# Attention scores for the exponentials as two 64-row tiles of TensorE, in neighbouring banks

## The diff under test

The matmuls that fill `exp_ps` read only the 64 rows of `ks` and `qs` that belong to their head, instead of all 128. In the last two slots of a group the banks pair heads 0 and 2, and 1 and 3, instead of 0 and 1, and 2 and 3, so that each bank uses one half alone; the value matmuls read them accordingly. In odd slots the exponential scores now come after the maxima's scores, so that the exponential scores of slots 1 and 2, 3 and 4, and so on, and of slot 9 and the next group's slot 0, stand next to each other on PE, in different halves. The maxima's scores keep 128 rows; their second part in a bank no longer has the start flag.

```diff
+        def half(s):
+
+            return slice(64 * s, 64 * s + 64)
+
...
                     nc.tensor.matmul(bank[:, at:at + width], qs[par][:, p, i * P:width],
-                                     ks[par][:, p, s, 0:width], start=True, stop=False,
+                                     ks[par][:, p, s, 0:width], start=at == 0, stop=False,
                                      skip_group_check=True)
...
                 else:
-                    parts = [(2 * (k - 8), 2, 0), (2 * (k - 8) + 1, 2, 2 * P)]
+                    parts = [(k - 8, 2, 0), (k - 6, 2, 2 * P)]
                 for c, j, at in parts:
                     p, s = head(g, c)
                     last = nc.tensor.matmul(exp_ps[k % 2][:, at:at + T - j * P],
-                                            ks[par][:, p, s, j * P:(j + 1) * P],
-                                            qs[par][:, p, j * P:T], start=True, stop=True)
+                                            ks[par][half(s), p, s, j * P:(j + 1) * P],
+                                            qs[par][half(s), p, j * P:T], start=True, stop=True)
...
-                        pr = prob[g % 2][:, 8 + c // 2, (c % 2) * 2 * P:(c % 2 + 1) * 2 * P]
+                        pr = prob[g % 2][:, 8 + c % 2, (c // 2) * 2 * P:(c // 2 + 1) * 2 * P]
...
                     for k in range(SLOTS):
-                        softmax_bank(b, g, k, par)
+                        if k % 2 == 0:
+                            softmax_bank(b, g, k, par)
                         if g < 2:
                             score_unit(b, g + 2, k, par)
                         elif not is_at(b, B - 1):
                             score_unit(b + 1, g - 2, k, 1 - par)
+                        if k % 2 == 1:
+                            softmax_bank(b, g, k, par)
```

## The program it belongs to

```python
q, k, v = proj(wq, bq), proj(wk, bk), proj(wv, bv)      # (8, 16, 512, 8)
q, k = rope(q), rope(k)
att = einsum('bhtd,bhsd->bhts', q, k) / sqrt(8)
att = softmax(where(causal, att, NEG_BIG))
y = einsum('bhts,bhsd->bhtd', att, v) -> (8, 512, 128)
x = layernorm(x + y @ wp.T + bp)
x = layernorm(x + dequant(quant_fp6(x)) @ dequant(quant_fp6(weight)).T + bias)
```

## The kernel as it stood

| | |
|---|---|
| median of 3 runs | 427.35 us (427.02 to 431.33) |
| the profiled execution | 427.71 us, its span 425.7 us |
| PE busy | 373.6 us, 88% |
| DVE busy | 326.1 us, 77% |
| ACT busy | 263.3 us, 62% |
| POOL busy | 253.5 us, 60% |
| mean granted clock of TensorE | 0.948 |

### Profiler output for the unedited kernel

The page is one execution under the profiler, slowest core; times in us unless marked ns, Lnnn a source line. Parts: engine busy times, 40 slices in busy tenths (PEclk is TensorE's granted clock), DMA queues, the critical chain, the costliest instruction groups (busy, mean ns, idle before and its releaser), DMA issues.

```text
span 425.7 us, 8029 instructions
## 1 busy us (share of the span) xinstructions
PE 373.6 (88%) x2817; PEld 240.7 (57%) x2817; DVE 326.1 (77%) x781; ACT 263.3 (62%) x510; POOL 253.5 (60%) x309
## 2 busy tenths in 40 slices
PE   4247999999999999999999999999999999998502
PEld 1035666666666656666666666665666666654301
DVE  4858867777898789879978789878987898753472
ACT  3310676666766777586767776678667666777121
POOL 9194436245694668565785579465954385549451
PEclk9757999999999999999999999999999999999855
DMA  5599951496029821893149703972179100100000
GB/s 163 163 145 214 107 118 52 76 123 128 5 75 132 98 99 52 124 119 112 52 78 125 148 5 92 131 82 101 53 100 126 29 3 1 28 26 27 0 25 25
DMA packets 23368, 35.78 MB, mean 84 GB/s; under 512 B 3040, under 2 KB 12128, under 8 KB 22816
## 3 DMA queue, kind: packets, MB, share of 16 engines
q1 hardware_dynamic: 21824, 33.30, 42.8%
q10 hardware_dynamic: 1504, 1.97, 2.4%
HBM read 22.15 MB, written 12.58 MB: 82 GB/s over the span
## 4 chain that ended last, share of the span: by engine, by line
PE 69%; DMA 9%; DVE 8%; ACT 6%; issue 3%; POOL 3%; SPq 1%; ACTq 1%; POOLq 0%; DVEq 0%
PE exp_ps L524 20%; PE val_ps L544 17%; PE max_ps L503 14%; PE max_ps L506 6%; DMA qs<-maxrow 5%; PE misc L473 4%; PE misc L459 4%; DVE negmax L787 3%; ACT prob L680 3%; PE misc L466 2%; DMA fw<-ffn_w 2%; POOL rnd L1045 2%; ACT rot_b L659 2%; DMA ks<-k_parts 2%; DVE rnd L869 1%
## 5 line engine op out<-in xcount | busy, mean ns | idle before, releaser
L787 DVE TENSOR_REDUCE negmax<-max_ps 128x1 f32<-128x384 f32 (+2 forms) x448 | 218.8, 530 | 54.8 <-PE max_ps L506 51.4
L680 ACT ACTIVATE prob<-exp_ps 128x512 f32<-128x512 f32 x320 | 186.7, 595 | 91.3 <-PE exp_ps L524 88.7
L524 PE MATMUL exp_ps<-qs,ks 128*128 128x128 f32 (+3 forms) x512 | 165.0, 385 | 6.9 <-ACT prob L680 5.4
L1015 POOL TENSOR_SCALAR_AFFINE_SELECT prob<-prob 128x512 f32<-128x512 f32 (+1 forms) x160 | 90.6, 571 | 124.2 <-ACT prob L680 123.8
L503 PE MATMUL max_ps<-ks,qs 128*128 128x384 f32 (+3 forms) x512 | 132.3, 323 | 11.7 <-DMA ks<-k_parts 10.0
L524 PEld LDWEIGHTS exp_ps<-qs,ks 128*128 128x128 f32 x512 | 83.4, 191 | 76.1 <-ACT prob L680 62.8
L503 PEld LDWEIGHTS max_ps<-ks,qs 128*128 128x128 f32 x512 | 93.2, 196 | 16.0 <-issue 13.2
L544 PE MATMUL val_ps<-prob,val 128*32 128x512 f32 (+3 forms) x1024 | 88.6, 441 | 0.2 <-POOL prob L1015 0.2
L506 PE MATMUL max_ps<-causal_bf,ident_bf 128*128 128x256 bf16 (+1 forms) x320 | 85.5, 267 | 0.0
L506 PEld LDWEIGHTS max_ps<-causal_bf,ident_bf 128*128 128x128 bf16 x320 | 31.3, 98 | 42.0 <-issue 32.6
L692 ACT ACTIVATE x<-x,nmr,rstd 128x128 f32<-128x128 f32 x60 | 28.8, 487 | 22.4 <-DVE nmr L834 22.4
(11 more groups left out here) (77 smaller groups left out, 330.7 us busy)
## 6 DMA issues: line engine op xcount, KB each, us to landing
qs<-q_parts SPq DMA_DIRECT2D x28, 256.0 KB
ks<-k_parts SPq DMA_DIRECT2D x28, 256.0 KB, 8.9
q_parts<-part_hi SPq DMA_DIRECT2D x16, 256.0 KB, 2.6
xT<-xT SPq DMA_DIRECT2D x8, 256.0 KB, 3.0
q_parts<-rot_b SPq DMA_DIRECT2D x8, 256.0 KB, 2.4
x_res<-x SPq DMA_DIRECT2D x8, 256.0 KB, 6.2
y<-x SPq DMA_DIRECT2D x8, 256.0 KB, 2.6
k_parts<-part_hi SPq DMA_DIRECT2D x7, 256.0 KB, 2.0
```

Of the source, the lines that this page charges most:

```text
L524: last = nc.tensor.matmul(exp_ps[k % 2][:, at:at + T - j * P], ks[par][:, p, s, j * P:(j + 1) * P], qs[par][:, p, j * P:T], start=True, st ...
L680: nc.scalar.activation(prob[g % 2][:, k, :], exp_ps[k % 2][:, :], ACT.Exp, scale=EXP_SCALE).then_inc(exp_done, 1)
L787: return V.tensor_reduce(to, scores, X, ALU.max, negate=True)
L1015: G.affine_select(out=at, in_=at, compare_op=ALU.is_ge, fill=0.0, base=0, pattern=pattern, channel_multiplier=-1).then_inc(masked, 1)
```

## Forecast, written ahead of the run

The prediction took PE to bind in the steady stage and summed 427 - 40 (overlapped scores) + 32 (shape changes) + 13 (waiting for ACT) - 2 (two-part banks) = 430 us, range 402 to 452.

## Timing with the edit

The kernel now needs 15.9% more time.

The changed kernel takes 495.94 us (495.15 to 499.17 over six runs) against 428.0 us before: a ratio of 1.159, with a 95% interval of 1.154 to 1.164. That is 68 us more, outside the forecast range.

What follows compares the result with a forecast made beforehand.

Steps and rivals of the forecast that it cites:

- That PE binds and that a pair's second bank streams for nothing: In the steady stage PE is busy 49.38 of 50 us; hiding one of two scores saves up to 0.25 us a pair.
- The direct gain is roughly cancelled: On PE, shape changes cost 24 to 40 us in all, against 40 us gained by overlapping scores over 160 pairs.
- Twice a pair: PE changes its tile shape two times for each pair of exponential scores, 0.12 us a change, weight load included.
- ACT and its two banks, 13 us: A pair's second bank waits for both exponentials on ACT (595 ns a bank): 0.2 us in 64 pairs, 13 us.
- - 40 + 32 = - 8 us: In the forecast sum: 40 us saved by overlapping exponential scores on PE, 32 us lost to its shape changes.

## Afterwards

### Why the prediction was wrong

The main cause: TensorE pays for every visit to the 64-row shape, 0.34 to 0.39 us in the rows with the load of the next weights, while a bank hidden beside another saves 0.23 us; and the changed kernel makes 251 visits where the forecast counted 160. It took 495.94 us where 430 were forecast, 402 to 452; with the change's order but all scores in 128 rows it took 434.67 us, so 61.3 of the 68 us hang on the 64 rows.

- **That PE binds and that a pair's second bank streams for nothing** was right. The forecast gave the overlap up to 0.25 us a pair, 40 us in all. With both banks of a pair in one row half, two 512-column banks took 0.66 us from the first score to the maxima, in two halves 0.43, the same as one bank alone, so the second is worth 0.23 us. In 128 rows the second bank costs 0.23 us too. The whole kernel with one half took 33 to 38 us more for its 160 pairs, at a somewhat lower mean clock.
- **"The direct gain is roughly cancelled"** failed first in its price. The forecast put the two changes of shape of a pair at 0.15 to 0.25 us, 32 us in its sum, from the one change it had seen, from 128 rows to the values' 32-column tiles, 0.12 us after a mask matmul. It priced entering and leaving alike and took the loss of loading weights ahead to be in it. The traces show three terms for a lone visit: 0.12 us going in after a one-part mask, more behind other work (0.18 behind transposes); 0.11 us coming out, since what follows starts 0.42 to 0.43 us after the score instead of 0.31; and 0.10 us on the matmul behind, whose weights, formerly loaded 0.23 us ahead under the running score, are loaded only when its turn comes. A slot with one visit lasts 0.93 us instead of 0.59, so 0.34 us. In the old order with 64-row scores in all slots the kernel took 516.4 us, and with them in the even slots 474.0, against 427.85: 0.29 us a visit in both. That is less than 0.34, and the traces show where: matmul by matmul against the kernel before, a visit straight behind the values' own change of shape cost 0.18 us on average (87 visits), one with a two-part bank behind a mask 0.39 in the median (89 visits). The Trainium skill, TensorEngine Tiling (Array Packing), section Key Properties, says that a change of tiling mode drains TensorE. The trace agrees in direction: after a change, the next matmul begins 0.11 to 0.18 us later than without one.
- **"Twice a pair"**, one visit for each of 160 pairs, failed next, and this step the kernel's text would have told. In odd slots the projections, transposes and token rows of 128 rows are issued at the end of the slot, which now is between the two scores of a pair. They stand at 13 of the 20 pairs of a full sequence, and the trace has 251 visits, 91 more than the 160 of the kernel in which nothing parts them. A parted pair makes two visits and overlaps nothing. Moving that work ahead of the scores brought the kernel to 472.9 us although the move by itself costs 10.6 us (445.3 against 434.7 with 128 rows).
- **ACT and its two banks, 13 us:** the forecast let the second bank of a pair wait for ACT's exponentials. At most about half of that can be left for it, since the order alone costs 6.8 us, all its effects together. The mechanism isn't shown: with the order alone the idle time of PE that exponentials ended grew only from 5.4 to 7.0 us.

The sum as the runs give it: 427.9 before, + 6.8 for the order, + 27.7 for one visit in each of 160 pairs (0.17 us net of the overlap, from the two kernels with intact pairs, 472.9 and 445.3 us), + 33.6 that is left for the 91 parted pairs (0.37 us each) = 496. The first two are measured. The third is carried over from another order, and the fourth is the remainder, though its 0.37 us a parted pair fits the 0.34 to 0.39 us of a lone visit. The traces of the changed kernel and of the one with its order in 128 rows, compared matmul by matmul, give a like split: 0.57 us for each of 92 pairs that other work parts and 0.10 us for each of 59 that stay together (the few others stand beside the values' tiles or at the end, where scores have no maxima between them). The forecast had - 40 + 32 = - 8 us for what measured + 61.

The rows' own price for an intact pair behind transposes is a net 0.17 us (1.32 against 1.15 us from the transposes to the mask), as the whole kernel gives. Over these two traces, compared matmul by matmul, it is 0.10 us in the median for the 16 pairs of one-part banks behind a mask and 0.18 for the 34 of two-part banks.

### What to carry to other kernels

Before splitting TensorE into row tiles, write out its instruction order and count the changes of shape, everything that other stages put in between included; a visit must hold enough side-by-side work to beat its price, here 0.34 to 0.39 us against 0.23 us for one 512-column bank hidden. Price a change from all the gaps around it: into it, out of it, and the next matmul, whose weights no longer load ahead. A single pair of banks doesn't pay here even when nothing parts it (472.9 against 445.3 us); longer runs in 64 rows weren't tried.

### What the runs showed of the hardware

- Two 64-row matmuls in different row halves and different banks stream fully side by side: two 512-column banks took 0.43 us to the next matmul, as one did, and 0.66 us in the same half. The Trainium skill, TensorEngine Tiling (Array Packing), section Theoretical Speedup, gives up to 2x for a small dimension of 64 or less. The trace agrees for the scores by themselves: the second bank adds nothing to the first's 0.43 us. The kernel lost time all the same.
- In 128 rows a weight load runs under the matmul ahead of it (201.29 under a score that began at 201.21). Behind a 64-row matmul the next 128-row load began only with its own matmul, and the matmul behind that came 0.10 us later. Behind the values' 32-column tiles it is the same (0.33 us from the maxima to their mask instead of 0.24).
- With both banks of a pair in one row half, TensorE's granted clock fell in some stretches of the profiled execution. The lowest stretch of 50 us had 0.63, and within it 310 to 340 us had 0.50, the level of 1.2 GHz; full is 2.4 GHz. The four falls between 60 and 470 us began 0.1 to 1.2 us after an idle time of PE of 1.03 us, in which it waited for ACT; two more such idle times had no fall behind them. The clock stayed low for up to 44 us with PE 100% busy. The twin kernel with two halves has six such idle times, and two falls behind them of under 4 us each. Why the clock stayed low longer with one half isn't shown.
